# Ternary weight strips by one sign and one combined operation, in a transformer layer on eight cores

**Profile.** One profiled execution on the slowest core, in us unless ns is written; L12 is line 12 of the kernel. 1 busy time (PEld: TensorE's weight loads), 2 busy tenths in 40 slices (PEclk: granted clock), 3 DMA queues, 4 the chain that ended last, 5 costly groups with the idle time before them and its releaser, 6 DMA issues.

```text
span 2570.2 us, 33963 instructions; the slowest of 8 cores (2555.8 to 2570.2 us)
## 1 busy us (share of the span) xinstructions
PE 2389.0 (93%) x11246; PEld 1091.4 (42%) x11414; DVE 1432.7 (56%) x1982; ACT 1261.4 (49%) x1495; POOL 99.7 (4%) x159
## 2 busy tenths in 40 slices
PE   4999999999989999999988889888889999999998
PEld 2444444444434444444433333333334444444443
DVE  5678888677667676776666666666652111111111
ACT  4667888755555545555466656666650111111111
POOL 1000000000000000000000000000000000000000
PEclk9999999999989999999999999999999999999999
DMA  7897787688754666665455555555538321232320
GB/s 250 278 298 224 231 242 239 227 276 276 244 184 164 217 226 213 210 232 204 145 180 178 189 179 172 184 196 193 169 136 275 114 103 46 90 111 96 109 66 33
DMA packets 91386, 475.26 MB, mean 185 GB/s; under 512 B 9936, under 2 KB 10064, under 8 KB 57552
## 3 DMA queue, kind: packets, MB, share of 16 engines
q1 hardware_dynamic: 71968, 371.36, 44.1%
q0 software_dynamic: 19248, 101.72, 11.6%
HBM read 404.88 MB, written 68.16 MB: 184 GB/s over the span
## 4 chain that ended last, share of the span: by engine, by line
PE 57%; DVE 15%; issue 10%; ACT 9%; DMA 7%; DVEq 1%; ACTq 0%; POOLq 0%; SPq 0%; POOL 0%
PE psb L833 12%; PE psa L833 11%; PE psa L609 9%; PE psa L826 7%; PE psb L826 7%; DVE arena L1315 4%; ACT arena L1010 4%; PE psa L693 3%; DMA arena<-w3s 2%; PE psb L693 2%; DVE arena L1415 2%; ACT arena L1007 2%; PE psa L594 2%; DVE arena L1374 1%; DVE arena L1150 1%
## 5 line engine op out<-in xcount | busy, mean ns | idle before, releaser
L826 PE MATMUL psa<-arena 128*128 128x512 bf16 x2358 | 554.4, 388 | 72.0 <-DVE arena L1381 68.5
L826 PE MATMUL psb<-arena 128*128 128x512 bf16 x2361 | 543.0, 381 | 15.7 <-ACT arena L1060 9.7
L1150 DVE BATCH_NORM_STATS2 arena<-arena 128x6 f32<-128x512 f32 x256 | 164.7, 682 | 507.5 <-ACT arena L1107 478.6
L826 PEld LDWEIGHTS psa<-arena 128*128 128x128 bf16 x2408 | 236.9, 99 | 369.2 <-issue 99.9
L826 PEld LDWEIGHTS psb<-arena 128*128 128x128 bf16 x2408 | 235.3, 98 | 309.3 <-issue 36.1
L1007 ACT ACTIVATE arena<-arena 128x2048 bf16<-128x2048 f32 (+1 forms) x132 | 264.3, 2002 | 204.4 <-DMA w3f<-arena 204.4
L1315 DVE TENSOR_TENSOR arena<-arena 128x2048 bf16<-128x2048 bf16 (+1 forms) x130 | 205.8, 1583 | 198.8 <-ACT arena L1010 198.8
L833 PE MATMUL psa<-arena 128*128 128x512 fp8e4 x1408 | 307.2, 380 | 4.9 <-DMA arena<-w3f 4.9
L609 PE MATMUL psa<-arena 128*128 128x512 bf16 x1250 | 305.3, 379 | 2.1 <-DVE arena L1195 0.6
L833 PE MATMUL psb<-arena 128*128 128x512 fp8e4 x1408 | 305.2, 379 | 0.0
L1010 ACT ACTIVATE arena<-arena 128x2048 bf16<-128x2048 f32 x132 | 263.1, 1993 | 22.5 <-DVE arena L1315 22.5
(11 more groups left out here) (133 smaller groups left out, 2197.7 us busy)
## 6 DMA issues: line engine op xcount, KB each, us to landing
arena<-w3s SPq DMA_DIRECT2D x88, 1024.0 KB, 6.3
arena<-w1s SPq DMA_DIRECT2D x88, 512.0 KB, 6.3
arena<-w2s SPq DMA_DIRECT2D x88, 512.0 KB, 6.6
arena<-w1s SPq DMA_DIRECT2D x44, 1024.0 KB, 5.8
arena<-w2s SPq DMA_DIRECT2D x44, 1024.0 KB, 5.9
arena<-x POOLq DMA_DIRECT2D x32, 1024.0 KB, 8.8
hids<-arena POOLq DMA_DIRECT2D x44, 512.0 KB, 4.6
arena<-wqk SPq DMA_DIRECT2D x40, 512.0 KB, 5.2
```

Source lines behind the costliest of these rows:

```text
L826: mm = pe.matmul(bank(4 * j + BANKS[prod]), w[:, 128 * d:128 * d + 128], tokens(prod, j, d), start=(d == 0 and prod in (1, 4, 5, 6)), stop ...
L1150: return dve.bn_stats(st_[:, 6 * b:6 * b + 6], src[:, 512 * b:512 * b + 512]).then_inc(s, 1)
```

**Timings so far.**

| what | value |
|---|---|
| time, median of 3 runs | 2575.57 us (2574.86 to 2638.12) |
| the profiled execution's own time | 2571.7 us |
| its span, slowest core | 2570.2 us (cores 2555.8 to 2570.2) |
| TensorE matmuls busy | 2389.0 us, 93% |
| VectorE busy | 1432.7 us, 56% |
| ScalarE busy | 1261.4 us, 49% |
| chain that ended last, by engine | TensorE 57%, VectorE 15%, issue 10%, ScalarE 9%, DMA 7% |

**Reference program.**

```python
def quantize(w):                      # ternary weights
    gamma = mean(abs(w))              # over the whole matrix
    return clip(round(w / (gamma + 1e-8)), -1, 1)

x = x + layernorm(attn(layernorm(x)))             # linear attention, then out @ Wo.T
h = layernorm(x)
hidden = sigmoid(h @ quantize(w1).T) * (h @ quantize(w2).T)
x = x + layernorm(hidden @ quantize(w3).T)
# x: (8, 2048, 2048); w1, w2: (5632, 2048); w3: (2048, 5632); float32
```

**Patch.** Where two signs were made and added, there is now one: `sb = sign(w + t)`, and then VectorE computes `min(w > t, sb)`, which is 1, 0 or -1, in one operation with w's strip (float32) and `sb` (bf16) as its inputs. The values are half of those before, so two layer norm constants change with them. A strip's slot in the ring comes free with the combined operation instead of the second sign, and the wait for `w3t` (the store of the strip before) moves from ScalarE to VectorE. w3's 44 strips were dealt two to each of pairs 20 to 41; now even pairs get three and odd ones one, the third of an even pair being made ternary early in the next pair. Around Wo's tiles the order changes: `x_bias` ahead of `evict2` on ScalarE, one sum of absolute values ahead of `x1_tile` on VectorE and the other ahead of the third statistics, the first two strips in other places, and the thresholds' small matmuls later. At the start TensorE's first product of V goes ahead of the second transposition.

```diff
 for _m in range(20, 42):
-    Q3_AT[_m] = [2 * (_m - 20), 2 * (_m - 20) + 1]
+    Q3_AT[_m] = list(range(_k, _k + (1 if _m % 2 else 3)))
+    _k += len(Q3_AT[_m])
...
# sync: load_strip
-                    sp.wait_ge(c_sgn, SC.signs[SC.rows[p]])
+                    sp.wait_ge(c_q, SC.signs[SC.rows[p]])
...
# scalar: signs
-                    if m == 1:
-                        act.wait_ge(b_x1, 15)
-                    elif m >= 2:
-                        act.wait_ge(c_u, end_u(m - 2))
-                    dst = qop[m % 2][k % 2]
                 else:
                     w = 2
                     if k == 0:
                         act.wait_ge(g_thr, 3)
-                    after(act, w_st, 16 * k)
-                    dst = w3t
-                act.activation(dst, src, AF.Sign, bias=thr[:, 2 * w:2 * w + 1],
-                               saturate=False if kind == "w" else None)
                 after(act, c_q, c - 1)
-                act.activation(sb, src, AF.Sign, bias=thr[:, 2 * w + 1:2 * w + 2]).then_inc(c_sgn, 1)
+                act.activation(sb, src, AF.Sign, bias=thr[:, 2 * w:2 * w + 1]).then_inc(c_sgn, 1)
...
# scalar: Wo's tiles
                 rstd_o(i - 1)
+                x_bias(i - 1)
                 if i >= 2:
                     evict2(i - 2)
-                x_bias(i - 1)
+                if i in (12, 14, 16):
+                    signs(("q", (i - 12) // 2))
...
# scalar: pairs
-                if w3:
+                if w3[1:]:
                     signs(("w", w3[1]))
                 for k, tb in OUTS[3:7]:
                     sigmoid(m, k, tb)
+                if w3[2:]:
+                    signs(("w", w3[2]))
...
# vector: Wo's tiles
                 neg_mean(i - 1)
+                if i < NT:
+                    use_pieces(("b", i), 0, 1)
+                else:
+                    threshold(1, 4, 2)
                 x1_tile(i - 1)
...
                 norm2(i - 1)
+                if i in (12, 14):
+                    add_plain((i - 12) // 2)
                 if i < NT:
+                    use_pieces(("b", i), 1)
                     stat_o(i, 2)
-                    use_pieces(("b", i))
...
-            def add_signs(row):
+            def ternary(row):
+                kind, k = row
+                n = SC.n[row]
                 dve.wait_ge(c_sgn, SC.signs[row])
-                kind, k = row
-                dst = qop[(k // 2) % 2][k % 2] if kind == "q" else w3t
-                dve.tensor_tensor(dst, dst, sb, OP.add,
-                                  saturate=None if kind == "q" else False).then_inc(c_q, 1)
+                if kind == "w":
+                    w, dst = 2, w3t
+                    after(dve, w_st, 16 * k)
+                else:
+                    m = k // 2
+                    w, dst = m % 2, qop[m % 2][k % 2]
+                    if m == 1:
+                        dve.wait_ge(b_x1, 15)
+                    elif m >= 2:
+                        dve.wait_ge(c_u, end_u(m - 2))
+                dve.scalar_tensor_tensor(dst, cring[SC.slot[n]], thr[:, 2 * w:2 * w + 1], sb, OP.is_gt, OP.min,
+                                         saturate=False if kind == "w" else None).then_inc(c_q, 1)
...
# vector: pairs
-                for k in Q3_AT.get(m - 1, [])[1:]:
-                    add_signs(("w", k))
+                for k in Q3_AT.get(m - 1, [])[2:]:
+                    ternary(("w", k))
                 if m + 1 < NPAIR:
-                    add_signs(("q", 2 * m + 2))
+                    ternary(("q", 2 * m + 2))
                 sum_u2(m, 1)
...
                 for k in Q3_AT.get(m, [])[:1]:
-                    add_signs(("w", k))
+                    ternary(("w", k))
                 hidden(m, 1, 3)
...
                 abs_sum(m, 1, 3)
+                for k in Q3_AT.get(m, [])[1:2]:
+                    ternary(("w", k))
```

More of the change, by code:

```diff
@@ L193 @@
 P_G3 = 19
+_k = 0
 for _m in range(20, 42):
-    Q3_AT[_m] = [2 * (_m - 20), 2 * (_m - 20) + 1]
+    Q3_AT[_m] = list(range(_k, _k + (1 if _m % 2 else 3)))
+    _k += len(Q3_AT[_m])
 G3_NTH, _c = {}, {0: 0, 1: 0}
@@ L472, in _ @@
                     load_strip(0)
-                if i == 14:
+                if i == 13:
                     load_strip(1)
@@ L489, in _ @@
             sp.wait_ge(h_st[1], 16 * 20)
-            sp.wait_ge(c_sgn, 2 * NHC + NHC)
+            sp.wait_ge(c_q, 2 * NHC + NHC)
             sp.wait_ge(c_g3[0], 44 - 18)
@@ L554, in _ @@
                     store_hid(m - 1, 0)
-                for k in Q3_AT.get(m - 1, [])[1:]:
+                for k in Q3_AT.get(m - 1, [])[2:]:
                     store_w3(k)
-                for k in Q3_AT.get(m, [])[:1]:
+                for k in Q3_AT.get(m, [])[:2]:
                     store_w3(k)
@@ L598, in _ @@
             t1(0)
-            for i in range(NT):
+            v_unit(0)
+            t1(1)
+            for i in range(1, NT):
                 if i + 1 < NT:
@@ L733, in _ @@
             for i in range(1, NT):
+                if i == 11:
+                    pe.wait_ge(b_xnt, 20)
+                    pe.wait_ge(g_sum, 1)
+                    pe.matmul(bank(5, 0, 1), onesf, gsum[:, 0:1], start=True, stop=True).then_inc(g_mm, 1)
                 if i == 1:
@@ L760, in _ @@
                     pe.wait_ge(b_xnt, 24)
-                if (k, tb) == (0, 1):
+                if (k, tb) == (0, 0):
+                    pe.wait_ge(b_cp, 60)
+                    sum_mm(4, 1)
+                if (k, tb) == (1, 0):
+                    pe.wait_ge(g_thr, 2)
+                if (k, tb) == (1, 1):
                     pe.wait_ge(b_xnt, 30)
-                    sum_mm(5, 1)
-                if (k, tb) == (1, 1):
                     t2(15, (3, 7))
-                    pe.wait_ge(g_thr, 2)
                 if (k, tb) == (0, 3):
@@ L974, in rstd_x1 @@
                 act.wait_ge(b_st2, i + 1)
-                act.activation(lnv2, mv2[:, 1:2], AF.Ln, bias=eps_ln4, scale=4.0).then_inc(b_ln2, 1)
+                act.activation(lnv2, mv2[:, 1:2], AF.Ln, bias=eps_ln).then_inc(b_ln2, 1)
                 act.wait_ge(b_ln2, i + 1)
@@ L1025, in _ @@
                     copy_o(i, 2)
+                    use_pieces(("b", i))
                     copy_o(i, 3)
-                    use_pieces(("b", i))
-                if i in (12, 15):
-                    signs(("q", i // 15))
             def sigmoid0(k, tb):
@@ L1068, in _ @@
             sigmoid0(0, 0)
[L1069 to L1072, removed]
+            signs(("q", 3))
             evict2(15)
-            signs(("q", 3))
-            for k, tb in PLAIN[4:]:
+            for k, tb in PLAIN[1:]:
                 sigmoid0(k, tb)
@@ L1110, in rstd_d @@
                 act.wait_ge(d_st, t + 1)
-                act.activation(lnv[0], mv[0][:, 1:2], AF.Ln, bias=eps_ln4).then_inc(d_ln, 1)
+                act.activation(lnv[0], mv[0][:, 1:2], AF.Ln, bias=eps_ln).then_inc(d_ln, 1)
                 act.wait_ge(d_ln, t + 1)
@@ L1140, in _, with use_pieces @@
             dve.memset(onesf, 1.0).then_inc(setup, 1)
-            def use_pieces(place):
-                for n in PC.of(place, "D"):
+            def use_pieces(place, lo=0, hi=9):
+                for n in PC.of(place, "D")[lo:hi]:
                     k = PC.rows[n][2]
@@ L1275, in norm2, with add_plain @@
                                   OP.subtract, OP.mult).then_inc(b_xn, 1)
+            def add_plain(k):
+                dve.wait_ge(c_sgn, k + 1)
+                dve.scalar_tensor_tensor(qop[0][k], cring[3], thr[:, 0:1], sb, OP.is_gt, OP.min).then_inc(c_q, 1)
             for b in range(3):
@@ L1280, in _ @@
             for i in range(1, NT + 1):
-                if i == 11:
+                if i == 12:
                     threshold(0, 5, 1)
@@ L1289, in _ @@
                     stat_o(i, 1)
-                if i == NT:
-                    threshold(1, 5, 2)
                 norm2(i - 1)
+                if i in (12, 14):
+                    add_plain((i - 12) // 2)
                 if i < NT:
+                    use_pieces(("b", i), 1)
                     stat_o(i, 2)
-                    use_pieces(("b", i))
                 if i == 15:
@@ L1304, in _ @@
                     dve.reduce_sum(gsum[:, 0:1], gcol[:, 0:88], axis=AXL.X).then_inc(g_sum, 1)
[L1305 to L1308, removed]
-            def add_signs(row):
-                dve.wait_ge(c_sgn, SC.signs[row])
-                kind, k = row
-                dst = qop[(k // 2) % 2][k % 2] if kind == "q" else w3t
-                dve.tensor_tensor(dst, dst, sb, OP.add,
-                                  saturate=None if kind == "q" else False).then_inc(c_q, 1)
+            def ternary(row):
+                kind, k = row
+                n = SC.n[row]
+                dve.wait_ge(c_sgn, SC.signs[row])
+                if kind == "w":
[10 more added lines that the diff above has]
+                                         saturate=False if kind == "w" else None).then_inc(c_q, 1)
```

(12 more changed lines are left out.)

**Effect.** Slower: a run takes 1.5% more time than it did.

The changed kernel takes 2612.16 us (median of 4 runs, 2606.78 to 2618.69) against 2575.22 us before. The ratio is 1.0148, 95% interval [1.0115, 1.018]: slower by 1.5%. The predicted 2512 us lies 100 us away, and the forecast had the direction wrong.

A forecast was written before the change was run, and what follows sets the result against it. The prediction took TensorE to bound the kernel, except where it waits. Gains of 47 us in the pairs and 16 us in Wo's tiles summed to 63 us, giving 2512 us, range 2482 to 2550.

The forecast's parts named there:

- What bounds the kernel: Whole kernel: TensorE bounds it except where it waits; 25.0 us a plain pair, 29.5 us a pair that quantizes w3.
- The price of the operation: VectorE's combined operation takes 2.35 us, replacing 1.23 us (w1, w2) and 2.28 us (w3); some 100 us more, mostly in idle time.
- Even pairs lose nothing: Even pairs that quantize w3: they should lose nothing after the change, where each of the 22 pairs lost about 4.5 us.
- Odd pairs lose 3.5 us, plus 1.2 us of reduced clock: Odd pairs, three strips in series: line 1381's sum ends 3.5 us late; two pairs lose 4.7 instead of 9.0 us, 47 us gained.
- strongest way to the other side: w3 wait holds VectorE; stores 5 us later cost odd pairs 10 us: about 2580 us, 2630 with even pairs; slower 0.04.
- 16 us gained in Wo's tiles: Wo's tiles: bias and one sum of absolute values move into waits, so most of TensorE's 17.8 us goes, say 16.
- The sum: Whole kernel: 47 us from the pairs and 16 us from Wo's tiles make 63 us gained, time 2512 us.

**Why the prediction was wrong.**

**The main cause.** The kernel became slower (2612.16 us against 2575.22) because making a w3 strip ternary now waits on VectorE for the store of the strip before, twice in a row, just ahead of the sums for which TensorE waits. With a second buffer for w3's ternary strips, and nothing else altered, the changed kernel takes 2524.86 us, and its pairs 83.0 us less. That is more than twice the 36.9 us that the change lost. A second and smaller cause lies in Wo's tiles, which took 11.4 us longer.

**What bounds the kernel: right.** TensorE does, except where it waits for VectorE in the pairs that make w3 ternary, and in Wo's tiles. The forecast's 25.0 and 29.5 us a pair are some 2% too long, since the trace lacks some matmul records (2377 and 2013, beside 2425 and 2055 weight loads, one to a matmul); by the weight loads they are 24.5 and 28.9 us, and the difference, 4.4 us a pair, stays.

**The price of the operation: right.** The 2.35 us was taken from the residual sum, an operation of the same kind and size, and 2.350 and 2.347 us were measured. VectorE's busy time rose from 1432.7 to 1535.1 us, 102.4 us where 100 were forecast; ScalarE's fell from 1261.4 to 1019.3 us.

**Even pairs lose nothing: right.** TensorE waited 11 and 12 times for the two sums of VectorE that it needs, and there are 11 odd pairs among the 22.

**Odd pairs lose 3.5 us, plus 1.2 us of reduced clock: wrong.** This is the step that failed. Two pairs take 60.3 us where their matmuls need 48.4, so they lose 11.9 us, not 4.7. The forecast had the third w3 strip "held until the second is stored", but put no length to it and left out that the second strip itself waits for the first one's store. In the chain of work that ended last both stores stand in full, 5.68 and 5.46 us from issue to landing. So the second strip of w3, an even pair's work, is made ternary 3.6 us after the odd pair's first matmul (1416.66 against 1413.09 us), and the third 8.5 us later (1425.12). TensorE waits 4.03 us for the sum `sum_u2`, which stands behind one more strip, and 3.44 us for `out22`, the sum that the forecast priced. The remaining 4.4 us go to matmuls at reduced clock. So the 3.5 us itself came out; the 4.03 us wait ahead of it was not in the forecast, nor were 3.2 of the 4.4 us of slower matmuls. Without those waits the two pairs lose 11.9 - 83.0 / 11 = 4.4 us, by the run with two buffers; the rest of the arithmetic (three strips of 4.3 us in series, 4.7 us lost) was therefore about right.

**Why the stores land late.** The trace of before had a median of 2.4 us from issue to landing, and the forecast's sum named no later one. In the changed kernel it is 5.6 us. The strip's slot now comes free with the combined operation and no longer with the second sign ahead of the addition, so that one semaphore lets go both the 1 MB load into the slot and the 256 KB store, and the load is issued 0.5 us ahead. With the load held until the store had landed, the median fell to 2.9 us, VectorE's waits from 78.9 to 22.5 us, and the time to 2547.64 us. The Trainium skill, page "DMA: Bandwidth & Descriptors", section "Queues, rings and completion order", says that the semaphore increment of a transfer "lands only after every earlier write from that SDMA engine, across its queues"; this case's trace agrees, a store behind a load being reported done after 5.6 us and one without it after 2.9 us. No run here tells that rule from the two transfers sharing the DMA engines. The prediction had named this as its strongest way to the other side, stores that land 5 us later and hold VectorE, at 2580 us, with a chance of 0.04 for slower. In its own terms that way loses 11 x (10 - 9.0) = 11 us in the pairs, which is 2587 us without its gain in Wo's tiles and 2571 us with it. Measured, 3.2 us later, twice in a row, was enough for 2612.16 us, together with Wo's tiles.

**16 us gained in Wo's tiles: wrong, the stage lost 11.4 us.** The forecast took it that one sum of absolute values moves into a wait. The piece of w2 that it sums had not been loaded by then: VectorE waited 55.5 us in 16 waits for it, and the residual sum, the second norm and the transposes stood behind. With both sums of a tile put behind its second norm, the stage took 263.4 us, 12.3 us less than before the change; so the earlier bias and the other moves together are worth nearly what was forecast, and the one early sum costs 23.7 us.

**The sum.** Forecast and measurement lie 100 us apart; the two causes measure 83.0 us in the pairs and 23.7 us in Wo's tiles, each by undoing it alone. They were not undone together, so that their sum would bring the forecast time is not shown. What stays open is the start: up to Wo's tiles the changed kernel took 482.4 us, and the four kernels of the experiments, with the same start, 480.0 to 480.6 us, against 478.1 us before; no run undid that part.

**The dealing three and one.** With two strips to each pair again, at their old places, the wait for stores went (3.1 us in all) without a second buffer, but TensorE waited 3.1 us in each pair behind three strips in series, and the time was 2580.58 us, as before the change within the interval. So one sign less gains next to nothing by itself here: 707.3 us over pairs 19 to 43, against 710.0 us before. The reason read from the chain is that the sign and the combined operation take turns on the one buffer `sb` (2.0 and 2.35 us); no run gave the signs a second buffer, so this is not shown by an experiment. Dealt three and one, and with stores that hold nobody, the kernel is 50 us faster than before (2524.86 us), although Wo's tiles still lose there.

**What to carry to other kernels.**

When work moves from one engine to another, list the waits that move with it, and ask of each what stands behind it in the new engine's order: ScalarE had waited 204.4 us for these stores, and 78.9 us of waiting for the same stores on VectorE made the kernel slower. If one event both frees a load's slot and starts a store that someone waits for, let the load wait for the store or give the store a second buffer. Before a filler is put into a gap on a critical engine, check that its input has landed by then.

**What the runs showed of the hardware.**

A load issued just ahead of a store has a large effect on it, which the prediction did not reckon with: a 256 KB store takes 2.3 us from issue to landing at best, 5.6 us in the median when a 1 MB load is issued 0.5 us ahead of it on another queue, and 2.9 us with that load held back.

The clock took more than the waits alone suggest. After waits of 4.03 and 3.44 us in the changed kernel, runs of 8 matmuls took 3.57 us each, at a granted clock of 0.50, the lower of the two levels (1.2 of 2.4 GHz). The length of the wait does not settle this by itself: with two w3t buffers TensorE waited 2.50 us twice, each time behind the same sequence, four runs of 24 matmuls and one of 8, and the next 8 matmuls took 3.46 us at a granted clock of 0.50 in one case and 1.89 us at 1.00 in the other. Rows of the changed kernel, as a window and from the timeline, and then the same of the one with two buffers:

```profile
1432.83:1436.40 3.57, 3.57 (x8) 1.02 (x8) 2.05 (x1) 1.35 (x1) 0.00 (x0) 0.50 0.76 225
1432.83 3.57 PE L833 MATMUL psb<-arena 128*128 128x512 bf16 x8 [4.03 <-DVE arena L1375]
```

```profile
1367.17:1370.40 3.23, 3.23 (x8) 1.16 (x9) 2.99 (x6) 0.00 (x0) 0.00 (x0) 0.50 0.33 137
1419.76:1421.50 1.74, 1.74 (x9) 0.79 (x10) 1.74 (x4) 0.00 (x0) 0.00 (x0) 1.00 0.63 264
...
1367.17 3.46 PE L834 MATMUL psa<-arena 128*128 128x512 bf16 x8 [2.50 <-DVE arena L1392]
1419.76 1.89 PE L834 MATMUL psa<-arena 128*128 128x512 bf16 x8 [2.50 <-DVE arena L1392]
```

So the waits that went saved more than their own length: with two buffers TensorE's waits for the two sums fell from 88.0 to 35.3 us, by 52.7 us, and the pairs by 83.0 us. Of the 11.9 us that two pairs lost in the changed kernel, 7.5 us were waits and 4.4 us slower matmuls: two runs of 8 took 3.57 us each where a third of 5.18 us is the full pace, and the 24 behind them 5.98 instead of 5.18 us.
